# Four graph layers on eight cores: nine of layer 2's sixteen stacks written by DMA, and four of layer 3's GpSimd tiles split between GpSimd and TensorE

## What was changed

Layer 2. TensorE now makes seven stacks: the first halves of heads 0 and 1, and the second halves of the keys of heads 0, 1 and 2. SyncE copies the other nine from the parts by DMAs inside SBUF, one for each group of 32 rows (128 KB where key and query go together, 64 KB for a query alone), on the queue of the adjacency loads: eight behind the load of chunk 2, four for head 3 behind that of chunk 3, and four for a query's second half behind each of the loads of chunks 3, 4 and 5. The second halves of the queries of heads 0 to 2 (row blocks 4 to 7) are waited for ahead of the scores of unit 12. The values' second half and its addition of the bias come before layer 2's loop in place of within it.

Layer 3. GpSimd gets 21 tiles in place of 20 (chunks 3, 5, 9, 11 and 13 give two, before 3, 5, 9 and 12). For four of its tiles, head 3 or 7 of chunks 0, 1, 8 and 9, ScalarE does the rectifier alone; it scales `v3` by c3 (128 x 32) and TensorE adds this times the edges with two more matmuls. In chunk 0 ScalarE reads the row factor in PSUM itself and keeps its copy afterwards.

```diff
+HEADS_BY_PE = 2
+KEYS_BY_PE = 3
+QUERIES_AT = 12
+QUERIES_BEHIND = (3, 4, 5)
-SHARED = (3, 5, 9, 12)
+SHARED = (3, 5, 9, 11, 13)
+SPLIT3 = ((0, 3), (1, 3), (8, 3), (9, 3))
...
+            def stack_by_dma(h, cs, rows_of, landed):
+                for group, (of_k, of_q) in enumerate(rows_of):
+                    rs = slice(group * DH0, (group + 1) * DH0)
+                    sp.dma_start(stacks[rs, h:2 * H0:H0, cs].bitcast(F32),
+                                 parts[h * DH0:(h + 1) * DH0, of_k:of_q + 1:of_q - of_k,
+                                       cs].bitcast(F32)).then_inc(landed, 16)
...
                 sp.dma_start(adj_stage[:, c % 2, :].bitcast(I32),
                              a["adj"][c * P:(c + 1) * P, :]).then_inc(adj_in[c % 2], 16)
+                if c == 2:
+                    sp.wait_ge(S["k_split"], 1)
+                    sp.wait_ge(S["q_split"], 1)
+                    for h in range(HEADS_BY_PE, H0):
+                        stack_by_dma(h, slice(0, HALF), ((0, 2), (1, 2), (0, 3), (1, 3)), stacks_in[h])
+                if c == 3:
+                    sp.wait_ge(S["k_split"], 2)
+                    sp.wait_ge(S["q_split"], 2)
+                    stack_by_dma(H0 - 1, slice(HALF, N), ((0, 2), (1, 2), (0, 3), (1, 3)), stacks_in[H0 - 1])
+                if c in QUERIES_BEHIND:
+                    h = QUERIES_BEHIND.index(c)
+                    for group, of_q in enumerate((0, 0, 1, 1)):
+                        sp.dma_start(qs[group * DH0:(group + 1) * DH0, h, HALF:N].bitcast(F32), ...
...
+                pe.wait_ge(S["v_ready"], 2)
+                values_of(1)
+                pe.wait_ge(S["k_split"], 2)
+                stack_head(1, 0, 0)
+                pe.wait_ge(S["q_stacked"], stacked(0, 1))
+                stack_head(1, 1, 0)
...
-                    if w < H0:
+                    if w == 0:
+                        pe.wait_ge(S["q_split"], NH)
+                    if w < HEADS_BY_PE:
                         pe.wait_ge(S["k_stacked"], stacked(1, h))
-                        pe.wait_ge(S["q_stacked"], stacked(1, h))
+                        pe.wait_ge(S["q_stacked"], stacked(0, h))
+                    elif w < KEYS_BY_PE:
+                        pe.wait_ge(S["k_stacked"], stacked(1, h))
+                        pe.wait_ge(stacks_in[h], 16 * 4)
+                    elif w < H0:
+                        pe.wait_ge(stacks_in[h], 16 * 8)
+                    if w == QUERIES_AT:
+                        pe.wait_ge(S["queries_in"], 16 * 4 * (H0 - 1))
...
                 scores(0)
-                stack_heads(1, range(2, 3))
+                for h in range(HEADS_BY_PE, KEYS_BY_PE):
+                    stack_head(1, h, 0)
                 scores(1)
-                stack_heads(1, range(3, 4))
-                pe.wait_ge(S["q_stacked"], stacked(1, 2))
-                values_of(1)
...
                     for i in range(NH):
+                        for k in split:
+                            mm(sums3[32 * k:32 * k + 32, i * HALF:(i + 1) * HALF], v3c(n, k),
+                               edge[:, c, i * HALF:(i + 1) * HALF], start=False, stop=False)
...
-                        link(go(tile, fac3[h], ACT.Relu, bias=nc3[:, c, h:h + 1]))
-                        go(tile, tile, ACT.Identity, bias=c3[:, c, h:h + 1]).then_inc(S["t3_ready"], 1)
+                        factor = accs if n == 0 else fac3[h]
+                        if (n, k) in SPLIT3:
+                            go(tile, factor, ACT.Relu, bias=nc3[:, c, h:h + 1]).then_inc(S["t3_ready"], 1)
+                            if n == 0:
+                                keep_factors(3, accs)
+                                act.wait_ge(S["v3_ready"], 1)
+                            go(v3c(n, k), v3[:, c, h, :], ACT.Copy,
+                               scale=c3[:, c, h:h + 1]).then_inc(S["v3c_ready"], 1)
+                        else:
+                            link(go(tile, factor, ACT.Relu, bias=nc3[:, c, h:h + 1]))
+                            go(tile, tile, ACT.Identity, bias=c3[:, c, h:h + 1]).then_inc(S["t3_ready"], 1)
...
                 for w in range(UNITS2):
                     row_max(w)
-                    if w == 0:
-                        stacked_queries(1, range(2, 3))
-                    if w == 1:
-                        stacked_queries(1, range(3, 4))
-                        values2(1)
...
             lower_parts(1)
-            stacked_queries(0, range(2, H0))
-            stacked_queries(1, range(0, 2))
+            values2(1)
             layer2()
```

More of the change, by code:

```diff
@@ L119 @@
     "dve_link act_link pool_link "
-    "k_psum q_psum k0_ready q0_ready k_hi q_hi k_split q_split stack_psum k_stacked q_stacked "
+    "k_psum q_psum k0_ready q0_ready k_hi q_hi k_split q_split queries_in stack_psum k_stacked q_stacked "
     "var_ready isd_ready h_ready hT_psum hT_ready v_psum v_ready "
@@ L141 @@
     "r3_psum fac3_ready v3_ready "
-    "p3_ready t3_ready p3_pool pv3_done o3_ready on3_psum on3_read cn3_ready cT3_psum cT3_ready o3_psum x_done")
+    "p3_ready v3c_ready t3_ready p3_pool pv3_done o3_ready on3_psum on3_read cn3_ready cT3_psum cT3_ready o3_psum x_done")
 class Links:
@@ L226, in build @@
         v3 = sb("v3", [P, T, H3, SLOT3])
+        v3_scaled = sb("v3_scaled", [P, len(SPLIT3), SLOT3])
         bnst = sb("bnst", [P, T, 6])
@@ L284, in stack_at @@
                 return slot[(2 + 2 * h + of_q) % 3][:, 0:HALF]
-            return (slot[2][:, HALF:N], acc[:, 0, :], slot[2][:, 0:HALF], acc[:, 1, :])[(2 * h + of_q) % 4]
+            return (slot[2][:, HALF:N], slot[2][:, 0:HALF], acc[:, 1, :])[h]
         def stacked(i, h):
-            return i * H0 + h + 1
+            return i * HEADS_BY_PE + h + 1
         def block_at(b):
@@ L348, in tile3, with v3c @@
             return ring3[VECTOR_ORDER.index((n, k)) % len(ring3)]
+        def v3c(n, k):
+            return v3_scaled[:, SPLIT3.index((n, k)), :]
         sums3 = acc[:].rearrange("p i c -> p (i c)")
@@ L362, in build @@
         adjT_in = [sem(f"adjT_in{c}") for c in range(T)]
+        stacks_in = {h: sem(f"stacks_in{h}") for h in range(HEADS_BY_PE, H0)}
         adj_in = [sem(f"adj_in{i}") for i in range(2)]
@@ L385, in _ @@
                              a["adj"][c * P:(c + 1) * P, :]).then_inc(adj_in[c % 2], 16)
+                if c == 2:
[10 more added lines that the diff above has]
+                    for group, of_q in enumerate((0, 0, 1, 1)):
+                        sp.dma_start(qs[group * DH0:(group + 1) * DH0, h, HALF:N].bitcast(F32),
+                                     q_parts[h * DH0:(h + 1) * DH0, of_q,
+                                             HALF:N].bitcast(F32)).then_inc(S["queries_in"], 16)
             for i in range(NH):
@@ L590, in project_values, with stack_head @@
                 last.then_inc(S["v_psum"], 1)
-            def stack_heads(i, heads=range(H0)):
+            def stack_head(i, h, of_q):
                 cs = slice(i * HALF, (i + 1) * HALF)
[L596 to L614, removed]
+                picked, shift = ((pick_k, 1), (pick_q, 2))[of_q]
+                flat = picked[:, h, :, :].rearrange("p r f -> p (r f)")
+                parts = (k_parts, q_parts)[of_q]
+                dst = stack_at(i, h, of_q)
+                mm(dst, flat[:, shift * DH0:shift * DH0 + P], parts[:, 0, cs], start=True, stop=False)
+                mm(dst, flat[:, 0:P], parts[:, 1, cs], start=False, stop=True).then_inc(S["stack_psum"], 1)
             def first_projections():
@@ L631, in queries_keys @@
                     if i == 1:
-                        stack_heads(0, range(1, 2))
+                        stack_head(0, 1, 0)
+                        pe.wait_ge(S["k_stacked"], stacked(0, 0))
+                        stack_head(0, 1, 1)
                     project_T(2, slot[0], wT[:, 4 + WK, :], i).then_inc(S["k_psum"], 1)
@@ L637, in queries_keys @@
                         values_of(0)
-                        stack_heads(0, range(0, 1))
-                stack_heads(0, range(2, H0))
-                stack_heads(1, range(0, 2))
+                        pe.wait_ge(S["k_split"], 1)
+                        stack_head(0, 0, 0)
+                        pe.wait_ge(S["q_split"], 1)
+                        stack_head(0, 0, 1)
+                pe.wait_ge(S["v_ready"], 2)
[4 more added lines that the diff above has]
+                stack_head(1, 1, 0)
             def values_of(i):
@@ L972, in layer3 @@
                     pe.wait_ge(S["p3_pool"], tiles_until(POOL_ORDER, n))
+                    split = [k for k in range(4) if (n, k) in SPLIT3]
+                    for k in split:
+                        pe.wait_ge(S["v3c_ready"], SPLIT3.index((n, k)) + 1)
                     for i in range(NH):
+                        for k in split:
+                            mm(sums3[32 * k:32 * k + 32, i * HALF:(i + 1) * HALF], v3c(n, k),
+                               edge[:, c, i * HALF:(i + 1) * HALF], start=False, stop=False)
```

(26 more changed lines are left out.)

## What the kernel has to compute

```python
# layer 2: dot-product attention, 4 heads of 32 features
q, k, v = (h @ w.T + b for each of q, k, v)              # split into heads
scores = q @ k.T / sqrt(32);  scores[adj == 0] = -inf
x = x + (softmax(scores) @ v) @ wo.T + bo
# layer 3: additive attention, 8 heads of 16 features, adj itself is the prior
p = h @ W[head]
e = leaky_relu((p @ a_src)[:, None] + (p @ a_dst)[None, :], 0.2)
e = e + softplus(beta) * log(adj + 1e-6);  e[adj <= 0] = lowest
x = x + concat_heads(softmax(e) @ p) @ W_out.T
```

## Where the time went without the edit

| | |
|---|---|
| time, median of 3 runs | 287.47 us (287.3 to 287.52) |
| the profiled execution: time, span of its slowest core | 288.15 us, 286.3 us |
| spans of the eight cores | 282.5 to 286.3 us |
| busy: TensorE, VectorE, ScalarE, GpSimd | 253.0, 237.5, 206.8, 186.1 us |
| first row maximum of layer 2 begins | 135.51 us |
| first and last VectorE tile of layer 3 begin | 220.04 us, 274.48 us |

### One profiled run, no edit

One profiled execution on the slowest core, in us unless ns is written; L12 is line 12 of the kernel. 1 busy time (PEld: TensorE's weight loads), 2 busy tenths in 40 slices (PEclk: granted clock), 3 DMA queues, 4 the chain that ended last, 5 costly groups with the idle time before them and its releaser, 6 DMA issues.

```text
span 286.3 us, 5289 instructions; the slowest of 8 cores (282.5 to 286.3 us)
## 1 busy us (share of the span) xinstructions
PE 253.0 (88%) x2011; PEld 136.7 (48%) x2011; DVE 237.5 (83%) x437; ACT 206.8 (72%) x294; POOL 186.1 (65%) x138
## 2 busy tenths in 40 slices
PE   3979889999997989879999999999997398789885
PEld 3542222223224678846767777777764122122224
DVE  3475989888998798687997999999858999999953
ACT  1354847887776798955899899887644999789921
POOL 7127175797746610139999999999620689977950
PEclk9997979999999999999999999999999669697999
DMA  4999000000000020002440000000000000000001
GB/s 120 209 326 322 25 0 2 1 0 2 0 3 1 0 76 0 2 0 78 143 149 1 2 2 2 0 2 2 3 1 0 0 2 0 0 2 0 0 2 73
DMA packets 3912, 11.15 MB, mean 39 GB/s; under 512 B 688, under 2 KB 944, under 8 KB 3888
## 3 DMA queue, kind: packets, MB, share of 16 engines
q1 hardware_dynamic: 3600, 10.16, 11.5%
q10 hardware_dynamic: 288, 0.66, 1.1%
HBM read 10.29 MB, written 0.52 MB: 38 GB/s over the span
## 4 chain that ended last, share of the span: by engine, by line
PE 46%; DVE 11%; ACT 6%; issue 2%; POOL 0%; DVEq 0%; ACTq 0%; POOLq 0%
PE psum L551 11%; PE acc L975 8%; PE acc L824 6%; PE psum L802 6%; DVE ring L1756 3%; PE psum L787 3%; PE acc L968 2%; DVE tiles L1756 1%; ACT edge L1104 1%; ACT edge L1098 1%; PE psum L929 1%; PE acc L847 1%; DVE ring L1605 1%; DVE hT L1756 1%; ACT tiles L1226 1%
## 5 line engine op out<-in xcount | busy, mean ns | idle before, releaser
L537 POOL TENSOR_TENSOR tiles<-tiles,edge 128x1024 f32<-128x1024 f32 x20 | 46.9, 2379 | 16.9 <-ACT tiles L1227 16.9
L1068 ACT ACTIVATE ring<-psum 128x1024 f32<-128x1024 f32 x32 | 31.1, 1021 | 18.6 <-PE psum L668 18.6
L1605 DVE CUSTOM_DVE_ANT_0 ring<-psum,maskB 128x1024 f32<-128x1024 f32 x32 | 39.0, 1217 | 0.0
L1153 ACT ACTIVATE ring<-ring,small 128x1024 f32<-128x1024 f32 x32 | 36.6, 1145 | 0.2 <-DVE small L1605 0.2
L478 POOL TENSOR_TENSOR xs<-xs,tC 128x512 f32<-128x512 f32 x13 | 20.8, 1599 | 22.4 <-DVE tC L1412 22.4
L975 PE MATMUL acc<-tiles,v 128*32 128x512 f32 x128 | 33.5, 671 | 1.2 <-POOL tiles L537 1.2
L551 PE MATMUL psum<-ident,ring 128*128 128x128 f32 x256 | 33.6, 274 | 0.0
L551 PEld LDWEIGHTS psum<-ident,ring 128*128 128x128 f32 x256 | 29.4, 140 | 5.5 <-issue 1.9
L1756 DVE SCALAR_TENSOR_TENSOR ring<-psum,vn,edge 128x1024 f32<-128x1024 f32 x24 | 29.1, 1278 | 1.6 <-issue 0.6
L498 POOL TENSOR_SCALAR maskB<-v 128x1024 bf16<-128x1024 int32 x8 | 28.9, 3637 | 2.0 <-DVE hn L1310 1.2
L1402 DVE TENSOR_SCALAR ring<-ring 128x1024 f32<-128x1024 f32 x26 | 21.8, 844 | 7.2 <-ACT ring L1068 6.8
(11 more groups left out here) (289 smaller groups left out, 676.8 us busy)
## 6 DMA issues: line engine op xcount, KB each, us to landing
edge<-in_adjT SPq DMA_DIRECT2D x8, 512.0 KB, 13.5
v<-in_adj SPq DMA_DIRECT2D x8, 512.0 KB, 3.3
rows<-in_rows ACTq DMA_DIRECT2D x1, 640.0 KB, 9.5
xin<-in_x SPq DMA_DIRECT2D x2, 256.0 KB, 3.4
out<-xs SPq DMA_DIRECT2D x2, 256.0 KB, 2.1
wT<-in_matrices SPq DMA_DIRECT2D x1, 320.0 KB, 15.1
wT<-in_matrices SPq DMA_DIRECT2D x1, 256.0 KB, 5.5
w<-in_L_gnn_W SPq DMA_DIRECT2D x2, 64.0 KB, 14.6
```

Source lines behind the costliest of these rows:

```text
L537: pool.tensor_tensor(tile, tile, edge[:, n % T, :], ALU.mult).then_inc(S["p3_pool"], 1)
L1068: go(ring[:, u % RING, :], slot[slot0(u)], ACT.Exp, scale=SCALE).then_inc(S["e0_done"], 1)
L1153: go(ring[:, w % RING, :], ring[:, w % RING, :], ACT.Exp, scale=-1.0, bias=nm2[:, w:w + 1], accum_out=z2[:, w:w + 1]).then_inc(S["p2_ready ...
L1605: v.tensor_tensor_reduce(out=ring[:, w % RING, :], in0=slot[1 - w % 2], in1=maskB[:, w // H0, :], scale=-SCALE, scalar=-FLOOR, op0=ALU.add ...
```

## Measured

New time over old: 1.0198, so slower.

The changed kernel takes 293.34 us (292.2 to 295.0) where the kernel before took 287.5 us (287.3 to 290.37) in the same comparison, four runs each: a ratio of 1.0198, 95% interval 1.0162 to 1.0235, so about 5.7 us slower. Some executions fall in a slower state of the chip: all ratios leave these out, while the medians of the experiments count them. The profiled execution took 292.2 us, with a span of 290.4 us on its slowest core, now core 1. The cores reach layer 2 up to 3.7 us apart in these two executions, so stages are measured on each core from marks of its own. This table, worked out from the traces, has the median over the eight cores; its first mark is the start of GpSimd's second mask, which stands right in front of the change.

A forecast was written before the change was run, and what follows sets the result against it. The prediction took TensorE to bound layer 2's further loop and VectorE to bound layer 3. It summed 287.5 - 2.3 (layer 2) - 1.3 (layer 3) = 283.9 us, 8 times in 10 between 282.4 and 286.4.

The forecast's parts named there:

- Layer 2 starts earlier: Start of layer 2: first row maximum near 134.2 us, 1.3 us earlier, and the third another 1.3 to 1.5 us earlier.
- 0.4 us for DMAs that land late: Layer 2: deduction of 0.4 us from the head start for late DMAs, leaving a gain of 2.3 us.
- the forecast gain of layer 2: Layer 2: the head start, less the deduction for late DMAs, carried on to layer 3, 2.3 us.
- The DMA queue as the way to the other side: Layer 2 loads: copies delay three by some 2 us each, GpSimd by 6, layer 2 by 3; about 289 us; slower 0.08.
- TensorE's work does not change, so the head start carries: Later loop of layer 2: bound by TensorE, work per unit unchanged, so the head start reaches layer 3; 2.3 us after deduction.
- The extra matmuls fall into TensorE's waits: Layer 3: the matmuls added for the split tiles run while TensorE waits anyway; no cost was counted.
- GpSimd carries the 21st tile without ending later: Layer 3: GpSimd begins over 2 us earlier and so takes one more tile of 2.34 us without ending later.
- One tile less for VectorE, 1.2 us: Layer 3, bound by VectorE with 44 tiles at 1.21 us: one less is worth 1.2 us; 1.3 us was counted.

## Afterwards

### Why the prediction was wrong

The forecast was 283.9 us, 3.6 us faster; measured were 293.34 us against 287.5. The main cause is in layer 3: the matmuls that the four split tiles add to TensorE do not fit into its waits. With the splits alone, on 20 GpSimd tiles, layer 3 took 71.3 us where it took 66.8, and VectorE waited 7.1 us for its tiles in place of 2.8. Each half of the change loses time by itself: the layer 3 half alone has a ratio of 1.0107 (1.0055 to 1.0158), the layer 2 half alone 1.0054 (1.0019 to 1.0090), both together 1.0198. What the whole change loses beyond the two (4.6 us by stages, against 2.3 and 0.9) is not placed. Step by step:

- **Layer 2 starts earlier: right, and undersized.** The forecast was 1.3 us for the first row maximum and 1.3 to 1.5 more up to the third. Counted from the start of GpSimd's second mask, right in front of the change, the first came 1.6 us earlier and the third another 1.8 us. (Of VectorE's copies six leave, 8 before and 2 after, where the forecast counted seven.)
- **"0.4 us for DMAs that land late": mis-sized.** TensorE stood still for 2.65 us on the slowest core, and 1.9 to 4.2 us over the eight, until the copies of head 3's second half had landed; at the fourth row maximum 0.3 us of 3.4 was left there, and the median core was 0.8 us behind the kernel before. This step alone took the forecast gain of layer 2. The four copies were issued the moment the parts were ready, over 2.75 us, and landed 3.7 to 4.1 us after their issue, where eight copies with no load under way took 2.4 to 2.5. So the 512 KB load issued in front of them can explain up to 1.7 of the 2.65 us (an estimate from these landing times); the order was not tried the other way round.
- **The DMA queue as the way to the other side: the right place, held too unlikely.** It was forecast as bytes that delay three loads, GpSimd by 6 us and layer 2 by 3, at a chance of 8%. Measured: GpSimd waited 3.5 to 4.9 us for adjacency loads. The loads did land later beside the copies (4.5 us in place of 3.3). What had been left out is the issue: SyncE spends about 0.6 us on each copy, and eight copies between two loads held the second back by 3.1 us. In the layer 2 half alone, with the queries' copies moved behind the next load, the same bytes and the same number, that load was issued 0.4 us after its buffer was free, GpSimd's wait fell from 3.9 to 2.2 us and layer 2 took as long as in the kernel before. The page "DMA: Bandwidth & Descriptors" of the Trainium skill, under "Issuing engines are not separate DMA queues", says that the time a sequencer takes to initiate a DMA is usually small relative to the DMA itself. For these copies of 64 and 128 KB the trace has 0.59 to 0.69 us of issue beside 2.1 to 4.1 us to landing, and the issues of eight in a row add up.
- **"TensorE's work does not change, so the head start carries": failed.** It left out that the loop also waits for GpSimd, whose slack behind the masks was smaller than its delay. At the inverse sums TensorE waited for GpSimd for 0 to 2.6 us over the cores (median 0.6), and 2.0 us in the layer 2 half alone, where the stacks of head 3 came earlier; no core did so before. With the queries' copies one load later this wait fell to 0.1 us (median). From 181 to 206 us the chain that ended last lay on GpSimd.
- **"The extra matmuls fall into TensorE's waits": failed, and this is the largest error.** They were counted as a few more matmuls of an engine with gaps. All of them use the quarter of the columns in which head 3 is summed, and this quarter needs twice as many rounds for a split chunk. With the layer 3 half alone chunks 8 and 9 took 6.3 and 3.4 us there on the slowest core (4.8 to 5.1 and 3.4 on five others) in place of 3.2 and 1.7. Those two come right where VectorE needs its buffers back. In the whole change VectorE, the bound of the stage, waited 4.7 us for buffers on the slowest core, 3.25 of them for these two chunks, where in the kernel before it waited 1.0 in all. The Trainium skill, in "TensorE: Matmul & The Clock Gate", "Part 3: Packing small matmuls — row/col tiling", has matmuls in different tile positions run at the same time. The trace agrees for the four sums of a chunk, which start within 0.02 us of each other (262.19 to 262.20 us in the kernel before). A fifth in an occupied position waits its turn there.
- **"GpSimd carries the 21st tile without ending later": failed.** It did start 2.3 us earlier. That is given back where the groups of heads meet: ScalarE's next step there is to copy a row factor that, by the program, TensorE writes only after VectorE's last tile with the old one. ScalarE waited 4.10 us for it in place of 1.71, and GpSimd stood still for 3.33 us in place of 1.88. With 21 tiles and no other change GpSimd ended 2.45 us after VectorE, and the stage took 68.4 us; with 21 tiles and splits in chunks 0 and 1 only, GpSimd began 2.3 us earlier and still ended 2.4 us after VectorE.
- **One tile less for VectorE, 1.2 us: the tile is as long as forecast, the gain did not come.** The forecast counted 1.3 us, 0.1 more than the tile. With 21 tiles and no split VectorE's first tile to its last took 54.4 us in place of 55.0, and with splits in chunks 0 and 1 only 54.9; in both GpSimd then set the end.

### What to carry to other kernels

Count DMA issues as well as bytes: on a queue that also feeds a back-to-back consumer, the copies that fit between two loads are limited by the issue time of one engine. A copy that is needed soon may land late beside a large load; to issue it ahead of the load is worth a try, which was not made here. Before giving an engine more work "in its gaps", look at whether the added matmuls can run beside the ones they join, whether they all land in one quarter of the columns, and whether the stage's bound waits for a buffer from that engine in just those chunks. A head start is worth something only if nothing later brings the engine back to a fixed point, such as a hand-over between two groups; look for the last such point and count the work behind it.

### What was not expected of the hardware

A DMA inside SBUF took SyncE 0.59 to 0.69 us to issue (means of four or eight in a row), whether it moved 64 or 128 KB. The 64 KB copies landed later than the 128 KB ones in the median (3.0 and 2.4 us), but eight of the twelve large ones ran with no load under way; the four large ones beside a load took 3.7 to 4.1 us, the small ones 2.1 to 3.5. Beside the copies the median landing time of the 512 KB loads rose from 3.3 to 4.5 us.

TensorE's granted clock stayed low for longer in the layer 3 half alone. On its slowest core it was 0.50 from 259 to 262 us and 0.51 from 262 to 265; in the kernel before it was 0.51 and then 1.00. In both, TensorE had stood still for about 1.2 us, up to 256.8 and 256.9 us, shortly before. So the bulk of chunk 8 ran at the lower of the two levels in both kernels (1.2 GHz, 1.07 us for a matmul) and chunk 9 at the upper one (2.4 GHz, 0.59 us), and the split doubled the time of a chunk at either level. Three of the eight cores showed this longer stretch; on them VectorE waited 3.80 us behind chunk 8, on the other five 2.10 us.
